# A graph-attention layer on eight cores: the first piece of the key weights on ScalarE's own DMA queue

## The chip, the cores and the metric

The kernel runs on the 8 cores of one Trainium2 chip, cores 0 to 3 on one die and 4 to 7 on the other. The program is the same on every core; each core works on one batch of the eight and holds its own copy of the weights, and no core waits for another. The metric is the device time in microseconds (us) of the slowest core. Before the change it is 234.09 us, the median of three runs (234.01 to 234.11).

## The reference, cut to what matters

```python
# x: (8, 1024, 384), adj: (8, 1024, 1024), about 2 in 1000 entries non-zero; H = 12 heads of HD = 32
h = maximum(layernorm(x), 0)
q, k, v = (split_heads(h @ W + b) for W, b in ((Wq, bq), (Wk, bk), (Wv, bv)))
scores = einsum('bhqd,bhkd->bhqk', q, k) / sqrt(32)
scores = where(adj > 0, scores + beta * adj, -9e15)          # adj shared by the heads
out = einsum('bhqk,bhkd->bhqd', softmax(scores), v)
return x + merge_heads(out)
```

All is fp32. The kernel gets nearly fp32 products out of rounded ones by splitting both factors into a high and a low part and adding three products (high by high, high by low, low by high).

## The kernel before, in words

A core's x has 1024 rows, which are 8 tiles of 128 rows (t = 0 to 7). The 384 features are 3 chunks of 128 (c = 0 to 2).

**The start.** SyncE issues all early loads from its queue (SP), one after another: the tiles 0 to 3 of x, each by itself (192 KB, into `xb`); the first 128 columns of the key weights Wk (192 KB, rows of 512 bytes, `load_w(0, Wk, ...)`); those of Wq; the two small biases; then the tiles 4, 5 and 6, 7 of x, the rest of Wk, the rest of Wq, Wv, and so on. Each load has a semaphore of its own (`x_ld[i]`, `wk_ld[i]`, `wq_ld[i]`).

**LayerNorm.** VectorE (DVE) takes the statistics of a tile (L629), gathers them for two tiles (L635, L637), GpSimd (POOL) makes the power -1/2 (L419), and DVE normalises (L643). DVE does this for the tiles 0 and 1 first, then takes the statistics of the tiles 2 and 3, then makes the low parts of the tiles 0 and 1 (L649), then normalises the tiles 2 and 3, in this order and in no other.

**Turning and splitting.** TensorE (PE) turns a normalised tile (L850, three transposes into one PSUM bank), ScalarE (ACT) writes its ReLU, rounded, as the high part `hT` (`split_h`, L525), and DVE writes the rest as the low part (L649). For the weights ACT copies the raw piece, rounded, into the high part of `wk` (`split_wk`, L515) and DVE takes the difference (L663). `split_wk(0)` waits for the semaphore of the first piece. ACT's program order is: tiles 0 and 1, first piece of Wk, tiles 2 and 3, first piece of Wq (L520), and then the staging of the projections (L534).

**PE at the start.** PE's program order is: 12 products of the identity that nobody reads (`warm`, L843); turn tile 0; turn tile 1; 7 more such products; the first key block for the columns of the tiles 0 and 1 (`project_first`, L895: high by high, which needs the high Wk piece and the high parts; then high Wk by the low parts); turn the tiles 2 and 3; the biases (L903); the rest of the first block; then the other key and query blocks (L883), V (L912) and the attention itself.

**The attention.** 96 units (12 heads by 8 tiles of queries) pass through scores on PE (L929), a masked maximum on DVE (L747), the exponential on ACT (L575), transposes on PE (L955), copies by ACT and DVE (L587, L761) and the product with V on PE (L979).

An engine takes its instructions in the order written out in the file; no scheduler moves them. What decides the order around the change is therefore the text of SP's and ACT's programs.

Of the kernel before, what the change touches and what calls it, by code (L numbers as in the profile page):

```python
# [21 lines left out]
P = 128  # L22
# [51 lines left out]
DMA = 16  # L74
# [80 lines left out]
def gnn_layer_kernel(nc, x, adj, Wq, bq, Wk, bk, Wv, bv, beta, out):  # L155
# [6 lines left out]
    with ctx:  # L162
        def sb(name, shape, where=ctx):
            return where.enter_context(nc.sbuf_tensor(name, shape, fp32))
# [4 lines left out]
        def sem(name):  # L169
            return ctx.enter_context(nc.semaphore(name))  # L170
# [24 lines left out]
        with ExitStack() as early:  # L195
            w_raw = [sb(f"w_raw{i}", [P, KC, D], early) for i in range(3)]
# [29 lines left out]
        def h_tile(part, t):  # L226

            return (hT0, hT1)[t // TPH][:, part, :, t % TPH]
# [17 lines left out]
        wk_ld, wq_ld = ([sem(f"{n}_ld{i}") for i in range(len(W_PIECES))] for n in ("wk", "wq"))  # L246
# [47 lines left out]
        def stack_q0(queue, c, j):  # L294

            for g, (_, b) in enumerate(TERMS):
                queue.dma_start(qs[HD * g:HD * (g + 1), GH * c + j, :],  # L297
                                stage(Q0, c, b)[HD * j:HD * (j + 1)]).then_inc(st_q0[c][j], DMA)
# [9 lines left out]
        def last_cols(a, first, count):  # L308

            cols = slice(first, first + count)  # L310
            return rows(a, PAIRS - 1).rearrange("(s p) d -> p s d", p=P)[:, :, cols]

        def load_x_res(queue, i, done):
            if i > 0:
                queue.wait_ge(out_st, DMA * GH * BATCHES[i - 1][1])
            for n in range(*BATCHES[i]):
                for j in range(GH):
                    queue.dma_start(x_res[HD * j:HD * (j + 1), n % NG], by_block(x, n, j)).then_inc(done, DMA)

        def store(queue, i, done):  # L320

            queue.wait_ge(res_done, i + 1)
            for n in range(*BATCHES[i]):
                for j in range(GH):
                    queue.dma_start(by_block(out, n, j), x_res[HD * j:HD * (j + 1), n % NG]).then_inc(done, DMA)

        @block.sync
        def _(sp):
            def load_x(i):
                tiles = slice(*X_TILES[i])  # L330
                sp.dma_start(xb[:, tiles, :], x_t[:, tiles, :]).then_inc(x_ld[i], DMA)  # L331

            def load_w(i, src, ld, n):
                cols = slice(P * W_PIECES[n][0], P * W_PIECES[n][1])
                sp.dma_start(w_raw[i][:, :, cols], src.rearrange("(c p) n -> p c n", p=P)[:, :, cols]).then_inc(ld, DMA)

            for i in range(4):
                load_x(i)
            load_w(0, Wk, wk_ld[0], 0)
            load_w(1, Wq, wq_ld[0], 0)  # L340
            for i, src in enumerate((bk, bq)):
                sp.dma_start(b_rows[KC * i:KC * (i + 1), :], src.rearrange("(c p) -> c p", p=P)).then_inc(b_ld, DMA)
            load_x(4)
            load_x(5)
            load_w(0, Wk, wk_ld[1], 1)
            load_w(1, Wq, wq_ld[1], 1)
            sp.dma_start(w_raw[2][:], Wv.rearrange("(c p) n -> p c n", p=P)).then_inc(wv_ld, DMA)
            sp.dma_start(nbeta[:], beta.rearrange("(o n) -> o n", o=1).to_broadcast([P, 1])).then_inc(beta_ld, DMA)
            for t in range(DVE_MASKS):
                sp.dma_start(adj_early[t][:], adj[P * t:P * (t + 1), :]).then_inc(adj_early_ld, DMA)  # L350
            sp.dma_start(b_v[:], bv.rearrange("(o n) -> o n", o=1).to_broadcast([P, D])).then_inc(bv_ld, DMA)

            def stack_k(c, j):
                for g, (a, _) in enumerate(TERMS):
                    sp.dma_start(ks[HD * g:HD * (g + 1), GH * c + j, :],
                                 k_stage[c][HD * j:HD * (j + 1), a]).then_inc(st_k[c][j], DMA)

            for c in range(KC):
                sp.wait_ge(kq_lo, BLOCK_ORDER.index((K1, c)) + 1)
                for j in range(GH):  # L360
                    stack_k(c, j)
            sp.wait_ge(kq_lo, BLOCK_ORDER.index((Q0, KC - 1)) + 1)
            for j in range(GH):
                stack_q0(sp, KC - 1, j)

            def stack_q1(j):
                for g, (_, b) in enumerate(TERMS):
                    sp.dma_start(qs[HD * g:HD * (g + 1), j::GH, :],
                                 q_stage[HD * j:HD * (j + 1), :, b]).then_inc(st_q1[j], DMA)

            def relay_sums(i):

                here = slice(0, BATCHES[i][1] - BATCHES[i][0])
                sp.wait_ge(ri_done, i + 1)
                if i >= 2:
                    sp.wait_ge(o_scaled, BATCHES[i - 2][1])
                for j in range(GH):
                    for b in range(GH):
                        sp.dma_start(r_block[i % 2][HD * j:HD * (j + 1), b, here],
                                     rinv[i % 2][HD * b:HD * (b + 1), j, here]).then_inc(r_ld, DMA)  # L380

            load_x_res(sp, 0, xr_ld)
            relay_sums(0)
            store(sp, 0, out_st)
            for j in range(GH):
                sp.wait_ge(qk_done, PAIR_UNITS + PAIR * (H - GH + j + 1))
                if j == 0:
                    sp.wait_ge(late_lo, KC)
                stack_q1(j)
            load_x_res(sp, 1, xr_ld)  # L390
            relay_sums(1)
            store(sp, 1, out_st)
            load_x_res(sp, 2, xr_ld)
            relay_sums(2)
            store(sp, 2, out_st)
            relay_sums(PAIRS - 1)
            sp.wait_ge(x_added, 1)
            sp.dma_start(last_cols(out, D - 2 * P, P), x_last[:, :, 0:P]).then_inc(out_st, DMA)
            for s in range(PAIR):
                sp.wait_ge(last_res_done, GH * (s + 1))  # L400
                sp.dma_start(last_cols(out, D - P, P)[:, s], x_last[:, s, P:2 * P]).then_inc(out_st, DMA)
            sp.wait_ge(out_p, DMA * GH)
            sp.wait_ge(out_st, DMA * (GH * (BLOCKED - 1) + 1 + PAIR))
# [106 lines left out]
        def _(act):  # L510

            def split_wk(n):
                cols = slice(P * W_PIECES[n][0], P * W_PIECES[n][1])
                act.wait_ge(wk_ld[n], DMA)
                nc.scalar.copy(wk[:, 0, :, cols].bitcast(f32r), w_raw[0][:, :, cols]).then_inc(wk_hi, 1)  # L515
# [7 lines left out]
            def split_h(t):  # L523
                act.wait_ge(ht_mm, t + 1)
                nc.scalar.activation(h_tile(0, t).bitcast(f32r),  # L525
                                     ps_h[t % 4][:, 0, 0:D].rearrange("p (c n) -> p c n", c=KC),
                                     ACT.Relu).then_inc(h_hi, 1)

            def stage_high(m):
                s, c = BLOCK_ORDER[m]  # L530
                act.wait_ge(kq_mm, m + 1)
                if m == 0:
                    act.wait_ge(b_moved, 2)
                nc.scalar.activation(stage(s, c, 0).bitcast(f32r), kq_bank(m), ACT.Identity,  # L534
                                     bias=(b_k if s < Q0 else nbq)[:, c:c + 1]).then_inc(kq_hi, 1)

            split_h(0)
            split_h(1)
            split_wk(0)
            split_h(2)  # L540
            split_h(3)
            split_wq(0)
# [81 lines left out]
        def _(dve):  # L624
            def statistics(t):
                for i, (first, _) in enumerate(X_TILES):
                    if t == first:
                        dve.wait_ge(x_ld[i], DMA)
                nc.vector.bn_stats(stats[:, t, :], xb[:, t, :]).then_inc(bn_done, 1)  # L629
# [9 lines left out]
            def normalise(t):  # L639
                for i, (first, _) in enumerate(STD_TILES):  # L640
                    if t == first:
                        dve.wait_ge(rstd_done, i + 1)
                nc.vector.tensor_scalar(xb[:, t, :], xb[:, t, :], mv[:, t, 0:1], rstd[:, t:t + 1],  # L643
                                        ALU.subtract, ALU.mult).then_inc(xn_done, 1)
# [453 lines left out]
```

## Time and profile before

| what | value |
|---|---|
| runs | 234.01, 234.09, 234.11 us |
| profiled execution, its own time | 233.97 us |
| its span, slowest core (0) | 232.2 us |
| spans of all cores | 231.0 to 232.2 us |
| PE busy | 225.9 us (97%) |
| DVE busy | 195.2 us (84%) |
| ACT busy | 186.9 us (81%) |
| POOL busy | 100.1 us (43%) |
| chain that ended last, on core 0 | PE 94%; DMA 3%, which is `w_raw<-in_L_gnn_Wk`; SPq 1% |

The span runs from the first to the last instruction of a core; the execution's own time is 1.8 us more. The last row is the page's account of the work that, followed back from the end, set the time: nearly all of it is PE, and the one transfer in it is a load of Wk. All times in the rows below are in us from the start of the core's span.

### The profile page before, as it was taken

To read this page: it belongs to the slowest core of one execution; us is meant where nothing else is said; L and a number is where in the kernel's file an instruction comes from. 1 tells how busy PE (TensorE), PEld (TensorE's weight loads), DVE (VectorE), ACT (ScalarE), POOL (GpSimd) and SP (SyncE) were. 2 spreads that over 40 slices of the span, in tenths; PEclk is the share of its full clock that TensorE was granted. 3 is DMA by queue.
4 is the path that set the end of the run, shared out by engine and by line. 5 is a ranking of instruction groups with operands and counts; after the bars stand their busy time and mean duration, and the time that the engine had idled before them with its cause. 6 is when DMAs were issued, how large, how long until landed. Compare 5 with 4: busy or idle time off the path is not lost.

```text
span 232.2 us, 5577 instructions; the slowest of 8 cores (231.0 to 232.2 us)
## 1 busy us (share of the span) xinstructions
PE 225.9 (97%) x2048; PEld 182.0 (78%) x2048; DVE 195.2 (84%) x352; ACT 186.9 (81%) x342; POOL 100.1 (43%) x91
## 2 busy tenths in 40 slices
PE   7799999999999999999999999999999999999994
PEld 7687899988877787778877787777877788777883
DVE  2779983659889998999989989899898998989952
ACT  2267320469999999999999999999999999999970
POOL 2123699971279208759700294992000001505060
PEclk9999999999999999999999999999999999999999
DMA  6994499989430200020337954002230000133011
GB/s 131 270 329 151 100 249 241 220 224 220 90 50 0 93 0 3 7 89 1 97 59 162 204 99 112 3 3 42 46 52 3 0 4 2 25 46 70 5 25 45
DMA packets 32567, 20.73 MB, mean 89 GB/s; under 512 B 24662, under 2 KB 28252, under 8 KB 32540
## 3 DMA queue, kind: packets, MB, share of 16 engines
q1 hardware_dynamic: 30572, 15.13, 29.0%
q0 software_dynamic: 1968, 5.25, 8.2%
q8 instruction: 16, 0.26, 0.5%
q14 instruction: 11, 0.09, 0.1%
HBM read 9.31 MB, written 1.57 MB: 47 GB/s over the span
## 4 chain that ended last, share of the span: by engine, by line
PE 94%; DMA 3%; SPq 1%; DVE 0%; issue 0%; ACT 0%; DVEq 0%
PE ps_t L955 38%; PE ps_s L929 19%; PE ps_o L979 18%; PE ps_s L883 7%; DMA w_raw<-in_L_gnn_Wk 3%; PE ps_o L883 3%; PE ps_t L912 3%; PE ps_o L912 3%; PE ps_s L991 2%; PE ps_s L895 1%; SPq L331 1%; PE ps_t L850 1%; DVE x_res L807 0%; PE ps_o L850 0%; ACT wk L515 0%
## 5 line engine op out<-in xcount | busy, mean ns | idle before, releaser
L747 DVE CUSTOM_DVE_ANT_0 prob<-ps_s,mask 128x1024 f32<-128x1024 f32 x96 | 115.3, 1213 | 5.7 <-PE ps_s L929 5.7
L575 ACT ACTIVATE prob<-prob,nmax 128x1024 f32<-128x1024 f32 x96 | 111.1, 1166 | 10.9 <-DVE nmax L747 10.9
L955 PEld LDWEIGHTS ps_t<-ident,prob 128*128 128x128 f32 x768 | 86.6, 141 | 15.8 <-ACT prob L575 8.2
L955 PE MATMUL ps_t<-ident,prob 128*128 128x128 f32 x768 | 97.0, 274 | 0.0
L587 ACT COPY pT<-ps_t 128x512 f32<-128x512 f32 x120 | 65.4, 591 | 7.8 <-PE ps_t L955 7.8
L929 PE MATMUL ps_s<-ks,qs 96*128 96x512 f32 x192 | 62.4, 425 | 0.0
L761 DVE COPY pT<-ps_t 128x512 f32<-128x512 f32 x72 | 49.7, 690 | 13.2 <-PE ps_t L955 10.7
L979 PE MATMUL ps_o<-pT,v 128*32 128x256 f32 x704 | 42.5, 382 | 0.1
L488 POOL TENSOR_SCALAR mask<-adj_t 128x1024 f32<-128x1024 f32 x6 | 21.8, 3640 | 34.7 <-DVE nmax L747 28.1
L979 PEld LDWEIGHTS ps_o<-pT,v 128*32 128x32 f32 x704 | 20.8, 109 | 19.2 <-issue 4.4
L929 PEld LDWEIGHTS ps_s<-ks,qs 96*128 96x128 f32 x192 | 30.8, 190 | 2.3
L452 POOL TENSOR_TENSOR o_sb<-o_sb,r_block 128x256 f32<-128x256 f32 x10 | 6.1, 632 | 46.6 <-DMA r_block<-rinv 46.5
L575 ACT ACTIVATION_READ_ACCUMULATOR prob<-prob,nmax 128x1 f32 x96 | 19.9, 207 | 0.0
L489 POOL TENSOR_SCALAR adj_t<-adj_t,nbeta 128x1024 f32<-128x1024 f32 x6 | 17.1, 2849 | 0.6
L491 POOL TENSOR_TENSOR mask<-mask,adj_t 128x1024 f32<-128x1024 f32 x6 | 14.4, 2394 | 0.5
L297 POOL DMA_DIRECT2D qs<-xb x24 | 12.3, 520 | 4.3 <-DVE wq L669 4.3
L883 PE MATMUL ps_s<-hT,wk 128*128 128x512 f32 x45 | 10.7, 392 | 0.0
L883 PEld LDWEIGHTS ps_s<-hT,wk 128*128 128x128 f32 x45 | 8.4, 188 | 2.2 <-issue 0.4
L534 ACT ACTIVATE k_stage<-ps_s,b_k 128x512 fp32r<-128x512 f32 x6 | 4.1, 689 | 6.9 <-PE ps_s L883 5.5
L525 ACT ACTIVATE hT<-ps_t 128x384 fp32r<-128x384 f32 x6 | 2.7, 491 | 7.2 <-PE ps_t L850 7.2
L419 POOL TENSOR_TENSOR rstd<-veps,expo 128x2 f32<-128x2 f32 (+1 forms) x3 | 2.7, 886 | 13.0 <-DVE veps L637 13.0
L747 DVE DVE_READ_ACCUMULATOR2_ANT nmax<- 128x1 f32 x96 | 8.0, 83 | 0.0
(75 smaller groups left out, 161.6 us busy)
## 6 DMA issues: line engine op xcount, KB each, us to landing
ks<-k_stage SPq DMA_DIRECT2D x36, 128.0 KB, 4.5
adj_t<-in_adj POOLq DMA_DIRECT2D x6, 512.0 KB, 3.8
qs<-xb SPq DMA_DIRECT2D x12, 192.0 KB, 3.7
qs<-xb POOLq DMA_DIRECT2D x24, 64.0 KB, 4.0
x_res<-in_x SPq DMA_DIRECT2D x36, 32.0 KB, 2.2
out<-x_res SPq DMA_DIRECT2D x36, 32.0 KB, 1.7
mask<-in_adj SPq DMA_DIRECT2D x2, 512.0 KB, 8.7
xb<-in_x SPq DMA_DIRECT2D x4, 192.0 KB, 3.6
```

The lines of the kernel that those rows point to most:

```text
L488: nc.gpsimd.tensor_scalar(m[:], adj_t[:], 0.0, MASKED, ALU.is_le, ALU.mult).then_inc(m_part, 1)
L489: nc.gpsimd.tensor_scalar(adj_t[:], adj_t[:], nbeta[:, 0:1], None, ALU.mult).then_inc(m_part, 1)
L491: nc.gpsimd.tensor_tensor(m[:], m[:], adj_t[:], ALU.add).then_inc(m_done, 1)
L575: nc.scalar.activation(p[:], p[:], ACT.Exp, bias=nmax[pair % 2][:, s, h:h + 1], scale=-1.0, accum_out=rsum[pair % 2][:, h % GH, h // GH, s ...
L587: nc.scalar.copy(pT[slot][:, TPH * half:TPH * (half + 1), s], ps_t[T_BANK[u, half]][:, 0].rearrange("p (k n) -> p k n", k=TPH)).then_inc(s ...
L747: nc.vector.tensor_tensor_reduce(out=prob[u % P_SLOTS][:], in0=ps_s[:, b:b + 2, :], in1=mask[t % (2 * PAIR)][:].rearrange("p (a n) -> p a ...
L761: nc.vector.tensor_copy(pT[slot][:, 0:TPH, s], ps_t[T_BANK[u, 0]][:, 0].rearrange("p (k n) -> p k n", k=TPH)).then_inc(first_by_dve, 1)
L883: last = nc.tensor.matmul(kq_bank(m), w[:, a, i, P * c:P * (c + 1)].bitcast(f32r), h_half(b, i, half).bitcast(f32r), start=(n == i == 0), ...
L912: last = nc.tensor.matmul(ps_v[t % 2][:, 0, 0:D], h_tile(a, t)[:, i].bitcast(f32r), wv[:, b, i].bitcast(f32r), start=(n == i == 0), stop=( ...
L929: last = nc.tensor.matmul(ps_s[:, 2 * (u % S_SLOTS) + k], qs[:, h, P * (t % TPH):P * (t % TPH + 1)].bitcast(f32r), ks[:, h, CW * k:CW * (k ...
L955: last = nc.tensor.transpose(ps_t[T_BANK[u, half]][:, 0, P * k:P * (k + 1)], prob[u % P_SLOTS][:, cols], ident[:])
L979: last = nc.tensor.matmul(weighed(n)[HD * j:HD * (j + 1), :], v[:, k, HD * h:HD * (h + 1)], pT[(GH * n + j) % T_SLOTS][:, k], start=(k == ...
```

## The change

The load of the first piece of Wk leaves SP's program, where it was the fifth load, and becomes ACT's first instruction. The copy of that piece into the high part (`split_wk(0)`, with its wait) moves on ACT from behind the tiles 0 and 1 to ahead of them. Nothing is added, and no other instruction changes its place.

```diff
@@ sync @@
             for i in range(4):
                 load_x(i)
-            load_w(0, Wk, wk_ld[0], 0)
             load_w(1, Wq, wq_ld[0], 0)
@@ scalar @@
+            act.dma_start(w_raw[0][:, :, 0:P], Wk.rearrange("(c p) n -> p c n", p=P)[:, :, 0:P]).then_inc(wk_ld[0], DMA)
+            split_wk(0)
             split_h(0)
             split_h(1)
-            split_wk(0)
             split_h(2)
             split_h(3)
             split_wq(0)
```

ACT's instructions from its start, before. `hT` is the high part of a turned tile, `wk_ld0` the semaphore of the first piece of Wk, `ht_mm` that of the turned tiles, and xN says how often a row stands:

```order
L525 ACT_TABLE_LOAD
L525 ACTIVATE hT<-ps_t 128x3x128 [waits ht_mm] x2
L515 CAST wk<-w_raw 128x3x128 [waits wk_ld0]
L525 ACTIVATE hT<-ps_t 128x3x128 [waits ht_mm]
L525 ACTIVATE hT<-ps_o 128x3x128 [waits ht_mm]
L520 ACTIVATE wq<-w_raw 128x3x128 [waits wq_ld0]
```

ACT's instructions from its start, in the changed kernel (its lines are one lower):

```order
L536 DMA w_raw<-in_L_gnn_Wk 128x3x128
L514 ACT_TABLE_LOAD
L514 CAST wk<-w_raw 128x3x128 [waits wk_ld0]
L524 ACTIVATE hT<-ps_t 128x3x128 [waits ht_mm] x3
L524 ACTIVATE hT<-ps_o 128x3x128 [waits ht_mm]
L519 ACTIVATE wq<-w_raw 128x3x128 [waits wq_ld0]
```

The load stands ahead of the table load, and the copy with its wait ahead of all four tiles.

SP's loads from its start, before:

```order
L331 DMA xb<-in_x 128x384 x4
L335 DMA w_raw<-in_L_gnn_Wk 128x3x128
L335 DMA w_raw<-in_L_gnn_Wq 128x3x128
L342 DMA b_rows<-in_L_gnn_bk 3x128
L342 DMA b_rows<-in_L_gnn_bq 3x128
L331 DMA xb<-in_x 128x2x384 x2
```

SP's loads from its start, in the changed kernel:

```order
L331 DMA xb<-in_x 128x384 x4
L335 DMA w_raw<-in_L_gnn_Wq 128x3x128
L341 DMA b_rows<-in_L_gnn_bk 3x128
L341 DMA b_rows<-in_L_gnn_bq 3x128
L331 DMA xb<-in_x 128x2x384 x2
```

The four tiles of x keep their places at the head of the queue; everything behind them moves up by one.

## Rows read from the trace of the kernel before

**Rows 1.** Spans and granted clocks of the cores.

```profile
core 0: 232.2 us, clock 1.000
core 1: 231.1 us, clock 1.000
core 2: 231.7 us, clock 1.000
core 3: 231.5 us, clock 0.999
core 4: 231.6 us, clock 0.997
core 5: 231.8 us, clock 1.000
core 6: 231.0 us, clock 1.000
core 7: 231.8 us, clock 0.999
```

**Rows 2.** Chain of work, core 0: start, duration, what (xN: instructions).

```profile
2.59 6.82 DMA w_raw<-in_L_gnn_Wk
...
9.43 0.52 ACT wk L515
...
9.99 0.98 PE ps_s L895 x6
10.98 0.33 PE ps_t L850 x3
```

**Rows 3.** Chain of work, core 7.

```profile
10.62 0.33 PE ps_t L850 x3
```

**Rows 4.** Chain of work, core 5.

```profile
2.11 5.81 DMA xb<-in_x
...
7.94 0.56 DVE stats L629
...
10.58 0.33 PE ps_t L850 x3
```

**Rows 5.** Chain of work, core 2.

```profile
7.05 1.11 PE ps_t L850 x6
8.16 1.56 PE ps_s L843 x14
9.72 0.72 PE ps_s L895 x6
10.44 0.33 PE ps_t L850 x3
```

**Rows 6.** Timeline, core 2, DVE: start, duration, engine, line, operation, what released it.

```profile
4.69 0.56 DVE L629 BATCH_NORM_STATS2 stats<-xb 128x6 f32<-128x384 f32 x1 [0.37 <-DMA xb<-in_x]
```

**Rows 7.** Chain of work, core 3.

```profile
1.19 3.32 DMA xb<-in_x
...
10.23 0.33 PE ps_t L850 x3
```

**Rows 8.** Timeline, core 0, all engines, from the start to 10 us.

```profile
0.73 1.81 SPq L331 DMA_DIRECT2D xb<-in_x  x4
...
2.59 0.43 SPq L335 DMA_DIRECT2D w_raw<-in_L_gnn_Wk  x1
...
6.97 0.88 ACT L525 ACTIVATE hT<-ps_t 128x384 fp32r<-128x384 f32 x2 [4.96 <-PE ps_t L850]
...
7.16 1.73 PE L843 MATMUL ps_s<-ident 128*128 128x128 f32 x14
...
7.98 1.01 DVE L649 SCALAR_TENSOR_TENSOR hT<-ps_t,hT 128x384 fp32r<-128x384 f32 x2
8.91 0.86 DVE L643 TENSOR_SCALAR xb<-xb,mv,rstd 128x384 f32<-128x384 f32 x2
```

**Rows 9.** Stretches of core 0: us, engines' busy time, PEclk, DMA share, GB/s.

```profile
2.00:3.00 1.00, 1.00 (x6) 1.00 (x6) 0.00 (x0) 0.01 (x1) 0.00 (x0) 1.00 0.93 283
3.00:3.70 0.70, 0.70 (x5) 0.70 (x5) 0.38 (x1) 0.00 (x0) 0.00 (x0) 1.00 1.65 244
3.70:4.40 0.70, 0.70 (x5) 0.70 (x5) 0.55 (x2) 0.00 (x0) 0.00 (x0) 1.00 0.27 15
```

## The prediction

> **What bounds the kernel now.** I read the spans of the cores first, then the chain of waits of each core up to 12 us, then the timelines of the start, and last the stretches with their DMA share.
>
> The metric is the slowest core, and that is core 0 with 232.2 us; the others have 231.0 to 231.8 [rows 1]. On core 0 the chain of waits runs through the load that the change moves: issued at 2.59, landed 6.82 later at 9.41, copied by ACT from 9.43 to 9.95, and at 9.99 PE begins the first key block (L895, six products), after which it turns tile 2 at 10.98 [rows 2]. PE had finished its seven warm-up products at 7.16 + 1.73 = 8.89 [rows 8], so it stood idle for 1.1 us.
>
> What matters is what the other cores do at this place. I take the start of the turning of tile 2 on PE as a mark (T) and compare it with the span:
>
> - core 0: T = 10.98, span 232.2, rest 221.2 [rows 1, 2]
> - core 7: 10.62, 231.8, rest 221.2 [rows 1, 3]
> - core 5: 10.58, 231.8, rest 221.2 [rows 1, 4]
> - core 2: 10.44, 231.7, rest 221.3 [rows 1, 5]
> - core 3: 10.23, 231.5, rest 221.3 [rows 1, 7]
>
> Whatever is gained or lost ahead of T arrives at the end unshortened: the rest is rigid to 0.1 us over a spread of 0.75 us in T. So the question is only what T is on the worst core afterwards.
>
> And the worst core need not be one that waits for Wk. Core 5 waits for the fourth tile of x (issued 2.11, landed 7.92, statistics at 7.94), which puts T at 10.58, 2.66 us after the landing [rows 4]. DVE takes these statistics ahead of the low parts that PE needs. Core 3 waits for the second tile of x (issued 1.19, landed 4.51), T is 5.72 us later at 10.23 [rows 7]. On core 2 the second tile lands just before 4.69 [rows 6] and T is 5.75 later at 10.44; its chain is PE from 7.05 on without a gap: six transposes, 1.56 us of warm-up, six products [rows 5]. Only the cores 0 and 7 wait for Wk.
>
> **The change part by part.**
>
> 1. Removed: the wait for Wk. The load is issued at about 0.73, when SP's first is issued and ACT has nothing but its table load, instead of 2.59 [rows 8]. It took 6.82 us as the fifth in its queue [rows 2]; the second tile of x took 3.32 on core 3 [rows 7]. So Wk lands between 0.73 + 3.3 = 4.0 and 0.73 + 6.8 = 7.5. I take 5, near the tile, since it has no load of its own queue ahead of it. The copy (0.52) then ends at 5.5, ahead of the first tile on ACT at 6.97 [rows 8], and costs nothing. At the late end, 7.5, the copy ends at 8.05 and the first tile, waiting behind it on ACT, is 1.1 late. The two high parts (0.88) would end at 8.9, the last low part half a microsecond later at 9.5, and T is some 10.1. That is still under the T of the other cores, so this wait costs nothing in either case.
>
> 2. What is late next on core 0 and 7. With Wk there, core 0's six products begin at 8.89 and take 0.72 as on core 2 [rows 5, 8]: T = 9.6. The second high-by-low product needs the low parts, at 7.98 + 1.01 = 8.99, and the turning of tile 2 the first of the normalised tiles from 8.91 on [rows 8]; both are in time. Core 0 gains up to 1.3 us, core 7 up to about 0.8 (to the level of its x path). The slowest core is then core 5 at 231.8, with core 2 at 231.7. If x came as before, the gain would be 232.16 - 231.84 = 0.3 us and no more, 0.14% of the time.
>
> 3. Added: Wk's 192 KB compete with the first tiles of x. In the stretch from 2.0 to 3.7 the DMA engines are full (shares 0.93 and 1.65, 283 and 244 GB/s); from 3.7 to 4.4 they nearly stand (0.27, 15 GB/s) [rows 9]. 192 KB at 283 GB/s are 0.7 us. The price for the second tile is therefore bounded: at most 0.7 if all of Wk goes ahead of it, and below by 0 if Wk fills the gap after 3.7 instead. A gain from this alone I exclude, since the two tiles ahead of the gap lose nothing to Wk today. If the engines take the queues in turn, a third to two thirds of Wk goes ahead of the second tile: 0.25 to 0.5. The issues, too, may be in each other's way: SP's four take 1.81 us, 0.45 each [rows 8], and if ACT's goes between them, the second tile is issued 0.43 later. Both act at once rather than one after the other, as a transfer that is issued later finds less in its way. I take 0.45 for the second tile.
>
> The Trainium skill (DMA: Bandwidth & Descriptors, "Issuing engines are not separate DMA queues") says that transfers issued by different engines run on the same 16 DMA engines and interleave, so that another issuer saves only issue time. The full stretch before 3.7 fits it and the nearly empty one after it does not; by the rule alone Wk would cost its 0.7 somewhere, and without it nothing.
>
> 4. The fourth tile of x. Ahead of Wk it is in the same place of the queue as before; Wq takes Wk's place behind it. If Wk is done by 5 it only meets Wk's remainder. Bounds: -0.3 (one load less in the same queue around it) and +0.7 (all of Wk ahead of it). I take +0.2.
>
> 5. Moved up: Wq's first piece, the biases, tiles 4 to 7 and the later weights are issued one slot, 0.43 to 0.47, earlier. None of them ended a wait on the path above; no gain, and it is what covers cores 0 and 7 when they run up to 1 us earlier.
>
> **The sum.** Core 2: T = 10.44 + 0.45 = 10.89, span 232.1. Core 3: 231.5 + 0.45 = 231.95. Core 5: 231.84 + 0.2 = 232.0. Cores 0 and 7: below these. Slowest 232.1 against 232.16, -0.1 us. The profiled execution took 233.97 with a span of 232.2, so 233.9 by its own time; it lies 0.1 under the median, and I forecast 234.0 on the scale of the runs. In words: the wait for Wk goes, and what is late next, x itself, sits only 0.3 us below it and is pushed up by about as much.
>
> **The rivals.**
>
> A. Wk fills the gap and x isn't delayed, or comes earlier. For it speaks the empty stretch at 3.7 to 4.4 [rows 9]. If x is as before: 232.16 -> 231.84, 233.8. If moreover the fourth tile lands earlier, because nothing but Wq is interleaved with it, then core 2 with its 10.44 is next and even it may draw a better second tile; with T near 10.2 as on core 3 the time is 233.3. That second form is the one that a measurement sees as faster.
>
> B. Slower: the second tile of x pays for the issue and for the bytes, one after the other. The place is the wait of DVE for the second tile, the price 0.43 + 0.7 = 1.1 us, T on core 2 = 11.55, span 232.8, time 234.7 to 234.8. The point from which it decides is a delay of 0.54 (T over 10.98) for any slowdown and 1.0 for one over 0.2%. The full shares before 3.7 speak for it, the gap behind them against.
>
> The Trainium skill (Perfetto Trace Analysis, "DMA Instruction — HWDGE (DVE, Sync)") says that the block that generates descriptors is locked for exclusive use by one of two issuing engines at a time. By it ACT's issue and SP's would exclude one another, which would be seen as a longer SP issue; before the change only SP issues in this stretch, so no row shows it.
>
> C. The change doesn't do what it says: Wk lands no earlier, as engines serve SP's queue first. If it landed at 9.4 as before, the first tile on ACT would wait behind it until 9.95 instead of 6.97, and T would be 9.4 + 2.6 = 12.0, a time of 235.1. Against it: nothing else is in its queue. It decides from a landing of 8.4.
>
> **How the numbers follow.** Within 0.2%, 0.47 us, is what a measurement of this kernel can't tell from no change. Forecast with the first form of A (x delayed by 0 to 0.9): chance 0.53, time 234.0, its own range 233.7 to 234.5. A's second form, faster: 0.23, 233.3. B: 0.19, 234.7. C: 0.05, 235.1. The slowest of eight draws sets the time, and a load that lands late on any core is enough; so the side above is not less likely than the side below. Range 233.3 to 234.8. Faster 0.23, same 0.53, slower 0.24.
>
> **What would show it right or wrong.** In the profile after: on every core the wait of ACT and PE for `w_raw<-in_L_gnn_Wk` is gone and the copy of Wk is finished before the first high part; the cores' chains go through the tiles of x or PE's warm-up; span minus T is still 221.2. The second tile's statistics on DVE begin about 0.45 later than before (around 4.0 to 4.7 now, 4.5 to 5.1 then): at no delay A is right, at over 0.9 B. Core 5's kind of wait, for the fourth tile, should still end near 7.9 on the worst core. The forecast is wrong if the worst T is under 10.5 or over 11.5, or if span minus T has changed, which would mean that something behind T wasn't covered.

## The result, and the profile after

The changed kernel takes 234.42 us (median of 10 runs) where the kernel before takes 234.05 (10 runs beside them). The ratio is 1.0032, 95% interval 1.0017 to 1.0047: it is slower, by 0.3%, which is small but clear of the interval. Medians are over all executions; ratios, and what is said below of undisturbed executions, leave out those in which the cores of a die shared a lower clock and a longer time, here one of 256.42 us. The forecast was 234.0, 0.1 us faster: the time lies in the forecast's range, but it moved the other way.

The profiled execution took 234.43 us. The spans of its cores, to be read beside [rows 1]:

```profile
core 0: 232.5 us, clock 1.000
core 1: 232.6 us, clock 1.000
core 2: 232.0 us, clock 1.000
core 3: 232.6 us, clock 0.997
core 4: 232.4 us, clock 1.000
core 5: 231.5 us, clock 1.000
core 6: 231.8 us, clock 1.000
core 7: 232.1 us, clock 1.000
```

The slowest core is only 0.46 us later (232.62 against 232.16), but core 0, which waited longest for Wk, is later too (232.5 against 232.2), and the mean of the eight has risen from 231.59 to 232.21, by 0.61.

The load itself did what it should. Timeline of core 0 of the changed kernel, to be read beside [rows 8] (start, duration, engine, what; in brackets the idle before and what ended it):

```profile
0.73 1.81 SPq L331 DMA_DIRECT2D xb<-in_x  x4
0.73 0.46 ACTq L536 DMA_DIRECT2D w_raw<-in_L_gnn_Wk  x1
1.23 1.28 ACT L514 ACT_TABLE_LOAD   x1 [1.23 <-PEq L1086]
...
5.24 0.51 ACT L514 CAST wk<-w_raw 128x384 fp32r<-128x384 f32 x1 [2.73 <-DMA w_raw<-in_L_gnn_Wk]
```

Wk lands at 5.22 here, 3.78 to 5.22 over the cores, where it had landed at 7.87 to 9.41. The copy is done long before the first tile. SP's four issues still take 1.81 us, with ACT's 0.46 right beside the first: the issues don't hold each other up.

What it cost stands in the chain of the same core, to be read beside [rows 2] and [rows 7] (start, duration, what):

```profile
1.18 4.52 DMA xb<-in_x
...
5.72 0.56 DVE stats L629
...
8.09 0.94 PE ps_t L850 x6
9.02 1.56 PE ps_s L843 x14
10.59 0.85 PE ps_s L895 x6
11.43 0.33 PE ps_t L850 x3
```

The second tile of x, issued at 1.18, now lands at 5.70. On this core it had landed at 4.00. No wait for Wk is left in any chain; instead the chains of seven cores begin with this tile, and that of core 1 with the fourth tile. The landing records of the traces, averaged over the eight cores (worst core in brackets), in us:

| | before | after |
|---|---|---|
| first tile of x | 3.5 (3.7) | 3.7 (4.1) |
| second tile | 4.15 (4.67) | 5.17 (5.70) |
| third tile | 5.85 (6.85) | 6.57 (7.14) |
| fourth tile | 7.20 (7.92) | 7.72 (7.98) |
| first piece of Wk | 8.45 (9.41) | 4.47 (5.22) |
| T, turning of tile 2 on PE | 10.32 (10.98) | 10.94 (11.43) |

Wk won 4 us, and the second tile lost 1.0. (Such means differ from profile to profile: with the very loads of before, the last experiment below has the second tile at 4.54 and the fourth at 7.48. Five profiles in which 192 KB of Wk are ACT's first load have the second tile at 4.99 to 5.39, so the mean loss lies between 0.45 and 1.24 us.) T is 5.73 us after the second tile on core 0, the distance that [rows 5, 6, 7] gave, so the loss goes straight into T wherever this tile decides. The distance from T to the end is 221.1 to 221.2 on seven cores. The exception is core 1, taken up below.

The DMA engines in the stretches of [rows 9], core 0 after (the last two numbers are DMA share and GB/s):

```profile
2.00:3.00 1.00, 1.00 (x6) 1.00 (x6) 0.00 (x0) 0.51 (x1) 0.00 (x0) 1.00 0.84 256
3.00:3.70 0.70, 0.70 (x5) 0.70 (x5) 0.04 (x1) 0.00 (x0) 0.00 (x0) 1.00 0.95 307
3.70:4.40 0.70, 0.70 (x5) 0.70 (x5) 0.52 (x1) 0.00 (x0) 0.00 (x0) 1.00 1.47 194
4.40:5.50 1.10, 1.10 (x8) 1.10 (x8) 0.00 (x0) 0.26 (x1) 0.00 (x0) 1.00 0.57 142
```

From 2.0 to 3.7 us this core moves about as much as before (471 KB against 454, by these rates); the thin stretch comes after it, later. From 2.5 to 3.5 us core 0 moves 328 rows of Wk (168 KB) and 93 rows of x (143 KB) in the trace's records of the transfers. About half of what is moved is Wk just when the second tile should come.

The Trainium skill (DMA: Bandwidth & Descriptors, "Issuing engines are not separate DMA queues") says that transfers interleave on the same 16 engines whoever issues them. The trace agrees: in that microsecond the rows of both queues are moved side by side, 328 of Wk and 93 of x.

### The profile page after: what moved, and what is told of

Same layout as the page of the kernel before. It is cut to its first block, busy times and chain, and to the rows that moved or that the text cites. A ratio compares the mean times of both kernels' runs of the same rounds, so it can differ in the third digit from the quotient of the medians.

```text
span 232.6 us, 5577 instructions; the slowest of 8 cores (231.5 to 232.6 us)
## 1 busy us (share of the span) xinstructions
PE 226.6 (97%) x2048; PEld 182.7 (79%) x2048; DVE 195.2 (84%) x352; ACT 187.1 (80%) x342; POOL 100.0 (43%) x91
## 4 chain that ended last, share of the span: by engine, by line
PE 93%; DMA 3%; DVE 2%; issue 1%; SPq 1%; DVEq 0%
PE ps_t L955 37%; PE ps_s L929 19%; PE ps_o L979 18%; PE ps_s L883 7%; PE ps_o L883 3%; PE ps_t L912 3%; PE ps_o L912 3%; DMA xb<-in_x 3%; PE ps_s L991 2%; PE ps_s L895 1%; PE ps_t L850 1%; SPq L331 1%; DVE prob L747 1%; DVE x_res L807 0%; DVE hT L649 0%
## 5 line engine op out<-in xcount | busy, mean ns | idle before, releaser
L843 PE MATMUL ps_s<-ident 128*128 128x128 f32 x38 | 7.2, 371 | 1.6 <-POOL ident L409 1.6
L843 PEld LDWEIGHTS ps_s<-ident 128*128 128x128 f32 x38 | 6.8, 280 | 1.6 <-POOL ident L409 1.6
```

The source lines that it names most:

```text
L843: nc.tensor.matmul(ps_s[:, 1, 0:P], ident[:], ident[:], start=True, stop=True)
```

## The experiments

Two theories at first. Theory 1: the bytes of the early load stand ahead of the second tile on the DMA engines. Its rivals: the place of ACT's copy; the mere use of a second queue; the number or length of the rows. Theory 2 was formed on the way: TensorE's clock has a part in it. Kernels of one group ran on the same chip, beside their own runs of the kernel before (median 234.56, 234.08, 234.36 and 234.41 in the four groups).

**The copy back in its old place.**

```diff
             act.dma_start(w_raw[0][:, :, 0:P], ...).then_inc(wk_ld[0], DMA)
-            split_wk(0)
             split_h(0)
             split_h(1)
+            split_wk(0)
```

> The changed kernel, but ScalarE's copy of the Wk piece stands where it stood before, behind the tiles 0 and 1; only the load is ScalarE's first instruction. Theory 1 (the load's bytes hold back the second tile of x): as the change, the second tile lands on average near 5.2 us over the cores instead of 4.15, the mean span of the cores is about 232.1 against 231.6 before, the time about 0.3% over before. Rival (the copy with its wait ahead of the tiles on ScalarE costs the time): back to before or better, mean span 231.5 or less.

Ratio to before 1.0056 (1.0036 to 1.0076). The second tile lands at 5.30 on average, as in the change. So the move of the copy is not what costs; it is the load. The mean span of 232.1 that was expected is 232.7, though, where this group's own runs of before have 231.95: a rise of 0.7, of which 0.5 remains over the cores that kept their clock. The change itself, run again below, has a ratio of 1.0062, so this version is not worse than it. Part of the rise shows in the profile, on core 0, whose span is 234.1. Stretches of it (PE, PEld, DVE, ACT, POOL busy, then granted clock, DMA share, GB/s):

```profile
6.00:8.00 2.00, 0.02 (x1) 0.00 (x0) 1.12 (x5) 0.00 (x0) 0.72 (x1) 1.00 0.89 212
8.00:10.00 2.00, 1.79 (x9) 1.79 (x10) 1.97 (x8) 0.70 (x2) 0.02 (x1) 0.54 0.86 253
10.00:11.00 1.00, 1.00 (x6) 1.00 (x6) 1.00 (x3) 0.68 (x2) 0.66 (x1) 0.50 1.13 332
11.00:12.00 1.00, 1.00 (x9) 1.00 (x8) 1.00 (x3) 0.00 (x0) 0.00 (x0) 0.71 1.03 291
```

TensorE's warm-up is over at 6.0, and the late tile leaves it idle until 8.2; then its granted clock is 0.50, the 1.2 GHz level, up to 11 us and more. The PE timeline of the same core:

```profile
8.21 1.54 PE L850 MATMUL ps_t<-ident,xb 128*128 128x128 f32 x6 [2.19 <-DVE xb L643]
9.54 2.70 PE L843 MATMUL ps_s<-ident 128*128 128x128 f32 x14
```

In the change's core 0 the same six transposes took 0.94 (after an idle of 1.78 us) and the fourteen products 1.73. T is 12.96 here, 1.4 us more than the 5.83 of the second tile plus 5.73: an estimate of what the fall costs on this core. That is theory 2. The cores 2 and 7 of this profile, 233.5 and 233.8 us long, have another reason, which stands with core 1 of the change below.

**The cost alone.** The kernel before, complete, plus one load that nobody uses:

```diff
+            act.dma_start(adj_t[:, 0:D].rearrange("p (c n) -> p c n", c=KC),
+                          Wk.rearrange("(c p) n -> p c n", p=P)[:, :, 0:P]).then_inc(extra_ld, DMA)
             split_h(0)
```

> The kernel before, all of it, with one more load: ScalarE's first instruction also brings the same 192 KB of Wk (512-byte rows) into a buffer that nobody reads. It has the cost of the change without what the change brings. Theory 1: the second tile of x lands about 1.0 us later (5.2 on average over the cores), and so do the later tiles of x by some tenths; the Wk piece lands later than 9.4 on the worst core; time 0.4 to 0.8% over before. Rival (the queue's own bytes are not what costs, but the missing Wk behind the tiles, or where the copy stands): second tile as before at 4.15, time as before.

Ratio 1.0063 (1.0034 to 1.0091). The second tile lands at 5.39 on average, the fourth at 8.13 instead of 7.20, Wk at 9.75 instead of 8.45 (worst 10.39). The load delays the second tile by itself, with Wk in its old queue and the copy in its old place. The time has further parts: the cores 1, 3 and 6 wait for Wk, which is later too, and core 0 had a clock of 0.986 and a span of 236.4, after 3.09 us of idle on TensorE.

**Half the bytes, the same number of rows** (the extra load with 64 columns in place of 128, so 384 rows of 256 bytes):

> The kernel before with an extra first load on ScalarE's queue of half the columns: 96 KB in 256-byte rows, as many rows (384) as the 192 KB load. If bytes are what holds back the second tile of x, it lands half as late as with 192 KB: 4.15 + 0.6 = 4.75 on average over the cores. If it is the number of rows, it lands at 5.2 to 5.4 as with 192 KB.

Ratio 1.0014 (1.0001 to 1.0027). Second tile at 4.79: 0.64 over the profile of before with 96 KB, 1.24 with 192 KB. It fell at the place that was expected for the bytes and not at that for the number of rows; one profile each, and a baseline that scatters by 0.4, leave the proportion itself rough.

**The same bytes in long rows** (the extra load is `Wk[0:P, :]`, 128 rows of 1536 bytes):

> The kernel before with an extra first load on ScalarE's queue of 192 KB in 1536-byte rows (128 whole rows of Wk) in place of 384 rows of 512 bytes. If the bytes count, the second tile of x lands as late as with the 512-byte rows (5.2 to 5.4 on average over the cores). If short rows are what is served out of turn or slowly, it lands at 4.6 or before.

Ratio 1.005 (1.0028 to 1.0073). Second tile at 4.96 on average (worst 5.75), which lies between the two expectations: 0.8 of the 1.24 us are there with rows like those of x itself. So long rows cost too; whether short ones add the other 0.4 is not settled, since means over one profile scatter by as much. Here the first tile was late as well, at 4.1 on average.

**The load later.** ACT waits for the first tile of x before it issues:

```diff
+            act.wait_ge(x_ld[0], DMA)
             act.dma_start(w_raw[0][:, :, 0:P], ...).then_inc(wk_ld[0], DMA)
             split_wk(0)
```

> The changed kernel, but ScalarE waits for the first tile of x (landed 3.3 to 3.7) before it issues the load of Wk. Theory 1: the second tile's bytes are mostly moved by then, it lands as before (4.15 on average), Wk lands near 6.5 to 7.5, the fourth tile of x up to 0.5 later (7.5 to 8.2). T is then 5.73 after the second tile or 2.66 after the fourth, 10.2 to 10.8; mean span 231.4 to 231.7, slowest core 231.8 to 232.0, time 0 to 0.2% under before and 0.3 to 0.5% under the change. Rival (two queues at once slow x whatever the moment): second tile as before, but the fourth 1 us later, T 11.3, slower than before.

This missed both expectations, by far: ratio 1.0154 (1.0123 to 1.0186). The second and the fourth tile came about as expected (4.29 and 7.40 on average), but Wk was not there at 7: it landed at 10.67 on average. The chain of core 2:

```profile
3.96 7.93 DMA w_raw<-in_L_gnn_Wk
...
11.91 0.51 ACT wk L514
12.43 0.78 ACT hT L524 x2
...
13.34 1.65 PE ps_s L896 x6
```

A load issued at 3.96 on a queue of its own landed 7.93 us later. Its first row moved at 6.8, and the transfers queued at SP went on meanwhile. The copy's place ahead of the tiles now matters: the high parts of the tiles 0 and 1, turned by 7.7, wait behind it until 12.4. TensorE was idle for 4 us, and its granted clock on this core was 0.50 from 13 to 18:

```profile
13.00:16.00 3.00, 2.66 (x12) 2.56 (x12) 2.11 (x5) 0.53 (x2) 0.00 (x0) 0.50 1.04 349
16.00:18.00 2.00, 2.00 (x10) 1.77 (x9) 1.72 (x6) 1.06 (x3) 0.00 (x0) 0.50 0.95 296
```

**The load 0.8 us later, the copy behind.** ACT waits for the identity (`act.wait_ge(c_set, 3)`), which puts the issue at 1.54, behind that of the second tile:

> The changed kernel, but ScalarE issues the load only when GpSimd has written the identity (at about 1.55 us, behind the issue of the second tile of x instead of beside the first), and its copy stands where it stood before. If what counts is whose bytes are in front, the second tile lands at 4.3 to 4.7 (0.15 to 0.5 over before, less than half of the change's 1.0), the fourth near 8.0, Wk near 5.5; no idle of TensorE long enough for its clock; T 10.4 to 10.9, time within 0.3% of before. If a second busy queue slows x wherever it starts, the second tile lands at 5.2 as in the change.

Ratio 1.0047 (1.0024 to 1.007). The second tile lands at 4.32, close to before: what counts for it is whether the load comes ahead of it, so far as expected. The rest missed, the time (0.47% over before where 0.3% was the bound) and the clock as well: 5 of 72 cores have one under 0.995. Wk lands at 8.57 on average (7.24 to 10.23), no earlier than on SP's queue, where it was issued a microsecond later, and the fourth tile at 8.68 instead of 7.20, on the worst core at 10.03. The chain of that core, 4:

```profile
2.12 7.91 DMA xb<-in_x
...
12.70 0.33 PE ps_t L851 x3
```

The clock of this core fell at 13.1. The idle ahead of it was only 1.67 us, with 0.62 us of products and 0.67 of idle behind it (PE timeline, then a stretch as above):

```profile
10.81 0.62 PE L896 MATMUL ps_s<-hT,wk 128*128 128x256 f32 x3 [1.67 <-ACT wk L514]
...
13.00:16.00 3.00, 3.00 (x16) 2.66 (x15) 2.61 (x8) 1.38 (x3) 0.00 (x0) 0.51 1.05 316
```

**One queue, Wk in third place** (SP issues tile 0, tile 1, Wk, tile 2, tile 3; nothing on ACT's queue):

> One queue again: SyncE issues tile 0 and 1 of x, then the Wk piece, then tile 2 and 3; ScalarE's copy stands ahead of the tiles as in the change. Theory 1 (bytes ahead of a tile delay it, whatever the queue): the second tile as before, 4.15; the tiles 2 and 3 later by the 192 KB, the fourth near 7.6 to 8.4; T up to 11.0, mean span 231.5 to 231.9, time within 0.2% of before. Rival (the loss is one of two queues being served in turn): no tile loses more than 0.2 us, Wk lands near 5.5, mean span 231.3.

Ratio 1.0043 (1.0022 to 1.0063). The second tile is untouched, 4.15. The third lands at 7.89 instead of 5.85, the fourth at 8.43 instead of 7.20 (worst 8.92), and Wk only at 6.73. The chains of five cores begin with the third tile, those of two with the fourth, as on the core with the latest T, core 3:

```profile
2.64 6.29 DMA xb<-in_x
...
8.95 0.56 DVE stats L631
...
11.59 0.33 PE ps_t L852 x3
```

T is 11.59 there, 2.67 after the landing. The rival, that the loss comes from two queues, falls: one queue loses as much (the mean span of the cores that kept their clock is 0.5 over before, as with the copy in its old place on the same chip), only at other tiles. The time is above the 0.2% that was expected.

**The change again, and TensorE's clock.** The change ran once more beside two versions of it: `WARM_UP` 16 in place of 12, and the same with `WARM_AFTER` (0, 3) in place of (0, 7).

> The changed kernel once more, beside the variants that come with it. Theory: mean span of the cores near 232.2, time 0.2 to 0.6% over before, and in some executions one core with a granted clock of 0.99 and a span 1.3 us or more over the others.

> The changed kernel with 16 products of the identity ahead of the first tile instead of 12, so that TensorE isn't idle for 1 to 2 us between them and the first tile. Theory 2 (besides the delay of the second tile, the idle that it opens now and then drops TensorE to the lower clock level, at 1.3 us and more a time): the cores with a clock of 0.99 vanish, the slowest core falls by 0.2 to 0.8 us in the mean over executions against the change, while the mean of the cores that kept their clock stays at 232.1. Rival (the late second tile is all): nothing changes, or the longer warm-up ends after the tile on some cores and costs 0.2 us.

> As the run with 16 products ahead of the first tile, and only 3 instead of 7 between tile 1 and the first key block. With Wk there early these 7 (1.56 us) stand in the chain of every core that waits for the second tile; 3 take 0.67. Theory: T comes 0.3 to 0.8 us earlier on these cores, until the low parts or the normalised tile 2 are what it waits for; slowest core 231.9 to 232.2, time at or 0.2% under before. Rival: DVE's low parts are already what comes last, and nothing changes.

| kernel | ratio to before | cores with a clock under 0.995 | mean span of the others |
|---|---|---|---|
| before | 1 | 0 of 248 | 231.6 |
| the change | 1.0062 (1.0038 to 1.0085) | 6 of 64 | 232.3 |
| 16 products first | 1.0029 (1.0016 to 1.0041) | 0 of 80 | 232.4 |
| 16 first, 3 behind | 1.0024 (1.0009 to 1.0039) | 0 of 88 | 232.2 |

The counts are cores times undisturbed executions. The six cores of the change with a clock of 0.991 to 0.993 have a mean span of 234.2, 1.9 us over the others; they lie in 4 of its 8 undisturbed executions, and each time the slowest core is one of them. With four more products ahead of the first tile they are gone, and the mean of the cores that kept their clock is the same. So the change has two costs: the late second tile, some 0.7 us in the mean over the cores, and now and then a fall of the clock behind it. In the 9 undisturbed executions of the first comparison it came once (0.991, core 0, 235.68 us). That is only part of why the ratio was smaller there: the executions without a fall are nearer to before as well (234.5 against 234.1 us in the mean, here 234.8 against 234.0). That the longer warm-up removes it is measured; the two intervals overlap slightly, the counts do not.

Fewer products behind tile 1 brought next to nothing (a mean span 0.14 us lower, and still 5.7 us from the second tile to T): the rival of that expectation holds. On core 3 of that kernel, with the second tile at 5.92, the chain goes tile, statistics, normalising, statistics, moments, low parts:

```profile
9.99 0.93 DVE hT L649 x2
...
11.06 0.59 PE ps_s L895 x3
11.65 0.33 PE ps_t L850 x3
```

DVE's low parts come last, 5.7 us after the tile, with or without the products.

**Fewer products in the kernel before** (`WARM_AFTER` (0, 3), nothing else):

> The kernel before with 3 instead of 7 products of the identity between tile 1 and the first key block. On the five cores whose chain has these products, T falls by up to 0.4; on the cores that wait for Wk or for the fourth tile nothing changes, so the slowest core stays: time within 0.1% of before, mean span 0.1 to 0.2 lower. Rival: TensorE's idle ahead of the first key block grows to 2 us on the cores that wait for Wk, its clock falls there now and then, and the time is 0.2 to 0.5% over before.

Ratio 0.9998 (0.9981 to 1.0014): no change, as expected for the time. The mean span is 231.9 as in its own runs of before (231.9), so the small gain expected on five cores isn't seen, and no core fell in clock. The warm-up products behind tile 1 bound nothing in the kernel before and next to nothing in the changed one, though the chains ran through them.

No version beat the kernel before.

## Why the prediction was wrong, step by step

- **What bounds the kernel.** T and the rigid rest held on seven of eight cores: 221.1 to 221.2 behind T. So did the distances: 5.73 from the second tile (core 0 after), 2.66 from the fourth (core 1 after, 7.96 to 10.62). But the rest was not as rigid as the five cores that the prediction listed made it look: core 4 before, which it left out, has T = 9.93 and a span of 231.6, a rest of 221.7. That only the cores 0 and 7 waited for Wk, with 0.3 us to be had, was right too.
- **Part 1, the wait for Wk.** Wk was expected at 5 and landed at 4.47 on average. The copy cost nothing in the change. Its place would cost only with a later landing than the prediction's bounds of 4.0 to 7.5, as the version that waits for the first tile shows (9.35 to 11.89).
- **Part 3, the second tile, is the step that failed.** The prediction put its delay at 0.45 us and bounded it by 0.7, the time of 192 KB at the full rate. It measures 1.02 on average over the two profiles, 1.7 on core 0. Single profiles scatter (0.45 to 1.24, see above), but the mean span of cores that kept their clock rose by 0.7 over many executions, although before the change part of the cores waited for something later than the second tile, and that points to more than 0.45. That the load's bytes do it is shown by the experiments; why they cost more than their time at the full rate is argued, not shown. The bound let Wk pass ahead once and the tile follow at the full rate. On core 0 what doesn't get through before 3.7 meets a slower stretch, at 194 and then 142 GB/s. And the gap at 3.7 to 4.4, on which the lower bound and rival A rested, was core 0's: in the same stretch before the change the eight cores moved 15 to 243 GB/s, core 2, whose T the sum started from, the most.
- **The issues.** No issue was delayed: 1.81 us for SP's four with ACT's beside them. The Trainium skill (Perfetto Trace Analysis, "DMA Instruction — HWDGE (DVE, Sync)") has the generator of descriptors locked for exclusive use by one issuing engine; no lengthened issue is seen here, so if there is a lock, it is shorter than these rows can show.
- **Part 4, the fourth tile.** +0.2 was expected; it was +0.52 on average, +0.06 on the worst core, and neither is clear of the scatter.
- **The sum.** With 1.02 in place of 0.45 the second tile alone puts core 2 at T = 11.46, span 232.7, 0.5 us over before; measured were a worst T of 11.43 and 232.6. That these agree is partly luck: on core 2 the tile lost only 0.52 (T = 10.92), and the worst T stands on core 0, where it lost 1.7. The mechanism was named, the size was half of what it is, and the sign hung on it: the prediction itself put the point of decision at 0.54.
- **Rival B** had the right place and nearly the right price (1.1 us), but not for its reason: it added a delayed issue to the bytes, and no issue was delayed.
- **What was left out** is TensorE's clock. The prediction followed a late tile to T and didn't ask what the idle ahead of it does to TensorE. The cores hit by a fall are 1.9 us longer in the mean than the others.
- **Core 1** is the exception to the rigid rest: T = 10.62, rest 222.0. Its ACT timeline shows the place:

```profile
64.76 0.69 ACT L565 ACTIVATE xb<-ps_o,nbq 128x512 f32<-128x512 f32 x1 [0.69 <-DMA qs<-xb]
```

The last of SP's long row of staging transfers lands late, and ACT waits 0.69 us for it; core 1 had been 0.8 us ahead of core 0 and lost it there. The same wait ended by the same transfer stands in three other traces (0.64 to 0.81 us; the extra load with core 7, the old place of the copy with core 7, Wk in third place with core 0), each with a rest of over 222.

A second way to such a rest, seen more often in these traces, is the other 384 KB of Wk. Core 7 of the kernel before with fewer products, which is the slowest of its profile, has T = 10.37 and a rest of 222.3, and its chain begins there:

```profile
5.36 9.93 DMA w_raw<-in_L_gnn_Wk
...
15.32 0.84 ACT wk L515
...
16.20 3.06 PE ps_s L883 x12
```

In nine cores of six traces this piece lands at 15.08 us or later and the chain begins with it; their rests are 221.9 to 222.8, the cores 2 and 7 with the copy in its old place and core 7 with the extra load are among them, and two of the nine have the loads of before. In the traces of before and of the change it landed by 14.54, and cost nothing. So the slowest core of an execution can be set by a load behind T, with or without the change. Whether the change makes that more frequent is not shown.

## What to carry to other kernels

At the start of this program the first few hundred kilobytes are a budget, and a second queue didn't enlarge it: to put a load first is to put another one later, here by more than its bytes take at the full rate. Before moving a transfer forward, list the landings of all cores and the distance from each to the end, and read a gap in the transfers on every core before counting on it; here the wait that was removed was 0.3 us longer than the next one, and the price was some 1.0. And where a change makes TensorE wait early, look at its granted clock over several executions, since a fall that one profile doesn't show can double the loss.

## What the runs showed of the hardware that was not expected

- From 2.0 to 3.7 us each core moves 228 to 303 GB/s in the mean, in both kernels. Then the rate drops on most cores, but not on all and not at the same moment, although more transfers had been issued: from 3.7 to 4.4 it is 15 to 243 GB/s before the change, and from 4.4 to 5.5, after it, 101 to 247. Why isn't settled.
- A load that is alone on its queue can be the slowest of all. Over the cores, issued at 0.73 it landed after 3.0 to 4.5 us (the change), at 1.54 after 5.7 to 8.7, at 3.5 to 4.1 after 5.8 to 7.9. On SP's queue, issued at 2.59 behind four others, the same load took 5.3 to 6.8.
- How long TensorE stands still does not decide alone whether its granted clock falls. It was still 1.00 after 1.78 us without work (core 0 of the change) and after 1.93 (core 5 of the version that waits for the first tile), and 0.50 after 1.67 (core 4 of the version that waits for the identity, where another 0.67 followed), after 2.19 and after 3.09 (the cores 0 of two experiments), for more than 3 us. A whole-span clock of 0.991 to 0.993 is the sign of one such fall; 0.986 went with a core that lost 3 to 4 us.
